# Routing one-hots four row tiles at a time, reciprocals in four pieces, and the shared expert's products dealt evenly over the attention steps

### What is the reference?

```python
xn = _layernorm(x)
# attention: holo_linear(x) = (x @ basis.T) @ (amp * cos(phase)).T, 32 harmonics
attn = softmax(einsum('bhqd,bhkd->bhqk', q, k) * scale)        # 16 heads, head_dim 64
out  = holo_linear(einsum('bhqk,bhkd->bhqd', attn, v) ...)
# experts
scores = softmax(x @ gate_w.T)
topk_w, topk_i = top_k(scores, 2)
topk_w = topk_w / (topk_w.sum(-1) + 1e-20) * 2.5
y = sum over e of combine[t, e] * (silu(x @ w_gate[e]) * (x @ w_up[e])) @ w_down[e]   # F = 1408
y = y + (silu(x @ sw_gate) * (x @ sw_up)) @ sw_down                                   # F = 2816
return x + attention(xn) + y
```

### What was edited?

The plan deals the items of the first half of the shared expert, its down products of row group 0 and 12 products of row group 2 evenly over the steps 1 to 132 (the steps with routing items left out), and the rest over the steps 133 to 255. The prefix sums over row tiles are made by TensorE in PSUM instead of a chain of 15 additions on VectorE. The one-hots of four row tiles are made by one instruction for each kind (`OHb`, `inT`) and two for the values `V`; eight matmuls then add up four row tiles in one bank, and VectorE reads it four times instead of sixteen. A head's reciprocal and its product are split into four pieces of 128 columns, one in each of the four steps after the head's end; in those five steps the routing pauses. The result of the last query block goes to a bank of `p_sc`.

```diff
-PX_STEP = 24
-OH_STEP = 40
+PX_STEP = 14
+OH_STEP = (31, 43, 53, 60)
+PIECES = 4
...
-def spread(items, first, last, into):
+def spread(items, steps, into):
 
     n = len(items)
     for k, it in enumerate(items):
-        into[first + (k * (last - first)) // n].append(it)
+        into[steps[(k * len(steps)) // n]].append(it)
 
 
 def fill_plan():
 
-
     plan = [[] for _ in range(NSTEP + 1)]
 
-    def gu(half):
+    def gu(half, cs, tgs):
         out = []
-        for c in range(NFS):
-            for tg in (2 * half, 2 * half + 1):
-                out += [("G", c, tg), ("U", c, tg)]
+        for c in cs:
+            for tg in tgs:
+                out += [("G", c, 2 * half + tg), ("U", c, 2 * half + tg)]
         return out
 
     def down(tg):
         return [("D", tg * 4 + tt, d, part) for tt in range(4) for d in range(2)
                 for part in range(3)]
 
-    spread(gu(0), 4, 110, plan)
-    spread(down(0), 110, 134, plan)
-    spread(down(1) + gu(1) + down(2), 134, 256, plan)
+    def down_with_result(tg):
+
+        t = tg * 4
+        if tg < 3:
+            return [("D", t, 0, 0), ("D", t, 0, 1), ("R", tg)] + down(tg)[2:]
+        return [("D", t, 0, 0), ("D", t, 0, 1), ("D", t, 1, 0), ("D", t, 1, 1), ("R", tg),
+                ("D", t, 0, 2), ("D", t, 1, 2)] + down(tg)[6:]
+
+    routed = (PX_STEP,) + OH_STEP
+    early = [s for s in range(1, 133) if s not in routed]
+    spread(gu(0, range(NFS), (0, 1)) + down(0) + gu(1, range(6), (0,)), early, plan)
+    spread(down_with_result(1) + gu(1, range(6), (1,)) + gu(1, range(6, NFS), (0, 1)) + down(2),
+           range(133, NSTEP), plan)
     plan[PX_STEP].append(("PX",))
-    for i in range(NT):
-        plan[OH_STEP + 3 * i].append(("OH", i))
-    for qb in range(3):
-
-        put = False
-        for s in range(64 * (qb + 1) + 2, NSTEP):
-            for k, it in enumerate(plan[s]):
-                if not put and (it[0] != "D" or it[2] == 0 or it[3] == 0):
-                    plan[s].insert(k, ("R", qb))
-                    put = True
-                    break
-            if put:
-                break
-    plan[NSTEP] = down(3)
-    plan[NSTEP].insert(2, ("R", 3))
+    for g, s in enumerate(OH_STEP):
+        plan[s].append(("OH", g))
+    for qb in (0, 2):
+        plan[64 * (qb + 1) + 7].insert(0, ("R", qb))
+    plan[NSTEP] = down_with_result(3)
...
+    def result_bank(qb):
+        return p_f[1][:, :] if qb < 3 else p_sc[:, 0:512]
+
     def bank_of(it):
+        if it == ("R", 3):
+            return 2
...
-                v.wait_ge(pe_done, M["pe", "item", ("PX",)])
-                own()
-                C.up()
-                v.tensor_copy(R_["tot"][:], p_f[0][:, 128:256]).then_inc(vec_done, 1)
-                C.up("evac", ("PX",))
-                v.tensor_copy(R_["rank"][:], p_f[0][:, 0:128]).then_inc(vec_done, 1)
-                C.up()
-                v.memset(R_["cum"][:, 0:8], 0.0).then_inc(vec_done, 1)
-                for i in range(1, NT):
-                    own()
-                    C.up()
-                    v.tensor_tensor(R_["cum"][:, i * 8:i * 8 + 8],
-                                    R_["cum"][:, i * 8 - 8:i * 8],
-                                    R_["tot"][:, i * 8 - 8:i * 8], ALU.add).then_inc(vec_done, 1)
-                    if i % 4 == 0:
-                        yield
-                own()
-                C.up()
-                v.tensor_tensor(E8["n"][:], R_["cum"][:, 120:128], R_["tot"][:, 120:128], ALU.add
-                                ).then_inc(vec_done, 1)
-                own()
-                C.up()
-                v.tensor_tensor(R_["rank"][:], R_["rank"][:], R_["cum"][:], ALU.add
-                                ).then_inc(vec_done, 1)
-
                 own()
                 C.up()
                 v.tensor_single_scalar(E8["ov"][:], E8["n"][:], 1024.0, ALU.is_gt
@@ -950,14 +942,17 @@
                 own()
                 C.up()
                 v.tensor_tensor(E8["ov"][:], E8["ov"][:], E8["t"][:], ALU.add).then_inc(vec_done, 1)
-                C.up()
-                v.memset(E8["vo"][:, 0:1], 0.0).then_inc(vec_done, 1)
-                yield
-                for e_ in range(1, E):
-                    own()
-                    C.up()
-                    v.tensor_tensor(E8["vo"][:, e_:e_ + 1], E8["vo"][:, e_ - 1:e_],
-                                    E8["ov"][:, e_ - 1:e_], ALU.add).then_inc(vec_done, 1)
+                own()
+                C.up()
+                v.scalar_tensor_tensor(
+                    before8.ap().rearrange("p (e f) -> p e f", f=8),
+                    earlier.ap().rearrange("p (e f) -> p e f", f=8), 0.0,
+                    bass.AP(E8["ov"], 0, [[8, 128], [0, 8], [1, 8]]), ALU.is_lt, ALU.mult
+                ).then_inc(vec_done, 1)
+                own()
+                C.up()
+                v.tensor_reduce(E8["vo"][:], before8.ap().rearrange("p (e f) -> p e f", f=8),
+                                AX, ALU.add).then_inc(vec_done, 1)
...
-                for i in range(NT):
+                for g in range(len(OH_STEP)):
+                    if g >= 2:
+                        yield OH_STEP[g - 2] + 1
+                        v.wait_ge(pe_done, M["pe", "item", ("OH", g - 2)])
                     for k in range(2):
-                        b_, s_, w_ = ("b1", "s1", "w1") if k == 0 else ("b2", "s2", "w2")
-                        o = (2 * i + k) % 4
-                        if i >= 2:
-                            v.wait_ge(pe_done, M["pe", "item", ("OH", i - 2)])
+                        b_, s_ = ("b1", "s1") if k == 0 else ("b2", "s2")
+                        o = 2 * (g % 2) + k
                         own()
                         C.up()
-                        v.tensor_single_scalar(OHb[o][:], R_["iotaR"][:], c[b_][:, i:i + 1],
-                                               ALU.is_equal).then_inc(vec_done, 1)
-                        vals = (float(i), lop1[:, :], c[w_][:, i:i + 1],
-                                c["wb1" if k == 0 else "wb2"][:, i:i + 1],
-                                c["wc1" if k == 0 else "wc2"][:, i:i + 1])
-                        for q, val in enumerate(vals):
-                            C.up("onehot", i)
-                            v.tensor_scalar(V[o][:, q * NTILE:(q + 1) * NTILE],
-                                            R_["iotaR"][:, 0:NTILE], c[s_][:, i:i + 1], val,
-                                            ALU.is_equal, ALU.mult).then_inc(vec_done, 1)
-                    if i:
-                        v.wait_ge(pe_done, M["pe", "item", ("OH", i - 1)])
-                        own()
-                        C.up("evac", ("OH", i - 1))
-                        if i == 1:
-                            v.tensor_copy(accT[:], p_f[1][:, 0:400]).then_inc(vec_done, 1)
-                        else:
-                            v.tensor_tensor(accT[:], accT[:], p_f[1][:, 0:400], ALU.add
-                                            ).then_inc(vec_done, 1)
-                    yield OH_STEP + 3 * i
-                v.wait_ge(pe_done, M["pe", "item", ("OH", NT - 1)])
-                own()
-                C.up("evac", ("OH", NT - 1))
-                v.tensor_tensor(accT[:], accT[:], p_f[1][:, 0:400], ALU.add).then_inc(vec_done, 1)
-                yield
+                        v.tensor_tensor(
+                            OHb[o].ap().rearrange("p (i r) -> p i r", i=4),
+                            bass.AP(R_["iotaR"], 0, [[128, 128], [0, 4], [1, 128]]),
+                            bass.AP(c[b_], 4 * g, [[16, 128], [1, 4], [0, 128]]),
+                            ALU.is_equal).then_inc(vec_done, 1)
+                        C.up()
+                        v.tensor_tensor(
+                            inT[k].ap().rearrange("p (i t) -> p i t", i=4),
+                            bass.AP(R_["iotaR"], 0, [[128, 128], [0, 4], [1, NTILE]]),
+                            bass.AP(c[s_], 4 * g, [[16, 128], [1, 4], [0, NTILE]]),
+                            ALU.is_equal).then_inc(vec_done, 1)
+                        yield
+                        for h in range(2):
+                            own()
+                            C.up("onehot", g)
+                            v.tensor_tensor(
+                                V[o][:, h * 10 * NTILE:(h + 1) * 10 * NTILE].rearrange(
+                                    "p (i q t) -> p i q t", i=2, q=5),
+                                bass.AP(inT[k], 2 * h * NTILE,
+                                        [[4 * NTILE, 128], [NTILE, 2], [0, 5], [1, NTILE]]),
+                                bass.AP(VL[k], (4 * g + 2 * h) * 5,
+                                        [[NT * 5, 128], [5, 2], [1, 5], [0, NTILE]]),
+                                ALU.mult).then_inc(vec_done, 1)
+                            yield
+                yield OH_STEP[-1] + 1
...
-                if it[0] in ("PX", "OH"):
-                    return
```

(62 more changed lines are left out.)

### What does the profiler show before the change?

How to read it: one execution, slowest core, us unless ns; L and a number is a source line. 1 busy time by engine, 2 the same in 40 slices (tenths; PEclk the granted TensorE clock), 3 DMA queues, 4 the chain that set the end, 5 groups by cost and what they waited for, 6 DMA issues and landing times.

```text
span 1722.8 us, 31801 instructions; the slowest of 8 cores (1674.4 to 1722.8 us)
## 1 busy us (share of the span) xinstructions
PE 1432.1 (83%) x11870; PEld 760.7 (44%) x11962; DVE 610.1 (35%) x1106; ACT 872.2 (51%) x807; POOL 370.1 (21%) x317
## 2 busy tenths in 40 slices
PE   2464887777789999999989997999999999899854
PEld 1232222222223333333323346685867759577544
DVE  6644345445542212333322221232322223233344
ACT  2444775555577757776766704342423324243254
POOL 3452000000000000000130003334332334323344
PEclk9856898889899999999999999999999999999855
DMA  5462577655689212443423626899989889995300
GB/s 135 101 145 76 103 159 159 106 103 114 134 160 144 74 50 74 50 45 37 48 47 67 142 86 121 169 138 168 167 145 193 129 171 166 162 186 99 50 2 2
DMA packets 152659, 190.64 MB, mean 111 GB/s; under 512 B 27700, under 2 KB 121908, under 8 KB 150464
## 3 DMA queue, kind: packets, MB, share of 16 engines
q0 software_dynamic: 85632, 123.61, 46.4%
q1 hardware_dynamic: 58560, 63.97, 12.9%
q10 hardware_dynamic: 8320, 1.05, 0.4%
HBM read 270.04 MB, written 158.33 MB: 249 GB/s over the span
## 4 chain that ended last, share of the span: by engine, by line
PE 74%; DVE 11%; ACT 5%; issue 5%; DMA 1%; POOL 1%; another core or an unknown queue 1%; DVEq 0%; POOLq 0%; ACTq 0%; SPq 0%
PE p_f L1571 17%; PE p_sc L1704 13%; PE p_f L1600 9%; PE p_f L1733 6%; PE p_sc L1617 5%; PE p_pv L1631 4%; ACT Pt L1377 3%; PE p_pv L1704 3%; PE p_sm L1704 3%; PE p_f L1674 3%; PE p_sm L1635 3%; PE p_pv L1733 2%; PE p_sm L1733 2%; DVE sum_t L1253 2%; DVE hT L1285 1%
## 5 line engine op out<-in xcount | busy, mean ns | idle before, releaser
L1377 ACT ACTIVATE Pt<-p_sc,bias 128x2048 bf16<-128x2048 f32 x256 | 503.6, 1967 | 256.3 <-PE p_sc L1617 250.0
L1571 PE MATMUL p_f<-xnT,gring 128*128 128x512 bf16 x1408 | 359.2, 402 | 36.3 <-DVE accT L1054 23.2
L1571 PEld LDWEIGHTS p_f<-xnT,gring 128*128 128x128 bf16 x1408 | 129.7, 102 | 219.3 <-issue 104.1
L1285 DVE TENSOR_TENSOR hT<-sg,p_sc 128x512 bf16<-128x512 bf16 x152 | 104.6, 688 | 211.3 <-PE p_sc L1704 143.4
L598 POOL DMA_INDIRECT out<-y,idxG x80 | 125.3, 1567 | 218.9 <-ACT y L1411 189.4
L1600 PE MATMUL p_f<-Dw,hS 128*128 128x512 bf16 x704 | 166.3, 382 | 0.3
L1704 PE MATMUL p_sc<-xT,wG 128*128 128x0 bf16 x1216 | 140.0, 254 | 24.2 <-issue 9.9
L444 POOL DMA_DIRECT2D gring<-sw_gate x22 | 19.6, 892 | 622.1 <-PE p_f L1571 516.7
L1400 ACT ACTIVATE sg<-p_sc 128x512 bf16<-128x512 f32 x152 | 90.3, 597 | 111.2 <-PE p_sc L1704 71.0
L1704 PE MATMUL p_sc<-xT,wU 128*128 128x0 bf16 x1216 | 140.0, 253 | 7.0 <-issue 7.0
L547 POOL DMA_INDIRECT xg<-xn,idxG x80 | 81.0, 1012 | 293.8 <-PE p_f L1674 280.4
(11 more groups left out here) (269 smaller groups left out, 1565.9 us busy)
## 6 DMA issues: line engine op xcount, KB each, us to landing
wG<-w_gate POOLq DMA_DIRECT2D x8, 2816.0 KB
wU<-w_up POOLq DMA_DIRECT2D x8, 2816.0 KB
wD<-w_down POOLq DMA_DIRECT2D x8, 2816.0 KB
gring<-sw_gate POOLq DMA_DIRECT2D x22, 512.0 KB, 8.2
gring<-sw_up POOLq DMA_DIRECT2D x22, 512.0 KB, 11.5
kept_g<-zeros SPq DMA_DIRECT2D x4, 2816.0 KB, 12.7
kept_u<-zeros SPq DMA_DIRECT2D x4, 2816.0 KB, 12.2
kept_d<-zeros SPq DMA_DIRECT2D x4, 2816.0 KB, 16.2
```

Of the source, the lines that this page charges most:

```text
L1285: v.tensor_tensor(h_cols(hT, u, cf, blk), cols(u, sg[k % 2]), cols(u, p_gu[k % 3][1]), ALU.mult).then_inc(vec_done, 1)
L1377: s.activation(Pt[st % 2][:, :], p_sc[:, :], AF.Exp, scale=0.125, bias=bias[:]).then_inc(act_done, 1)
L1571: mm = t.matmul(p_f[m][:, :], gring[k % 3][:, w0:w0 + 128], xnT[:, kc * T + tg * 512: kc * T + tg * 512 + 512], start=(kc == 0), stop=(kc ...
```

### How fast was the old version?

| | |
|---|---|
| median of 3 runs | 1724.66 us |
| the profiled execution | 1724.39 us |
| its span (slowest core) | 1722.8 us |
| spans of the 8 cores | 1674.4 to 1722.8 us |
| TensorE matmul busy | 1432.1 us (83%) |
| ScalarE busy | 872.2 us (51%) |
| VectorE busy | 610.1 us (35%) |
| mean granted TensorE clock, slowest core | 0.913 |

### Faster or slower?

The kernel now needs 6.0% less time.

The changed kernel takes 1618.74 us, the median of 4 runs (1612.52 to 1631.66), against 1734.88 us (1719.96 to 1745.5) before: ratio 0.9398, 95% interval 0.937 to 0.9425, so 6.0% faster. The profiled execution's spans are 1567.4 to 1615.4 us over the eight cores. Its length is taken core by core, from the start of the first to the start of the last of the 256 exponentials, as the median of the 8 cores of the profiled execution. By this measure it took 819.2 us before and 725.4 us after. The time from the start of the last exponential to the end stayed: 706.8 us before, 705.8 us after.

A forecast was written before the change was run, and what follows sets the result against it. TensorE bounds the kernel where the change acts, but VectorE holds the attention stage above that bound. Steps 677 us, cold start 12, waits and clock 25 give 714 us against 827; with 2 us more, 1,610, put at 1,615 us, range 1,590 to 1,655.

The forecast's parts named there:

- VectorE, and not TensorE's work, held the early steps: Attention stage, 160 to 500 us: head ends and one-hot pairs on VectorE delay fill banks; 23.2 us of TensorE's idle time.
- The pace of the early steps: Attention stage, first 111 steps (160 to 500 us): 3.06 us a step, TensorE busy 257 of 340 us, clock 0.88.
- undisturbed step: Attention stage: 2.70 us, from 1.83 us for one fill product and 0.88 us for scores, values and sums.
- both the rounds and the volume: Routing: ten operations of about 0.32 us per one-hot pair hold bank 1; sixteen rounds become four, 15-link sum to TensorE.
- some 20 steps that had no product: Attention stage: steps ending with ScalarE's exponential (1.98 us in the chain); the even deal fills them and splits two-product steps.
- The sum for the stage: Attention stage after the change: 677 us for 256 steps, plus 12 us and 25 us, 714 us; 113 us less than 827.
- The cold term: Start of the attention stage: 12 us added for the cold first steps.
- The term for waits: Attention stage: 25 us added for remaining waits and clock.
- the 115 us forecast: Whole kernel: 113 us from the attention stage and 2 us from its end, taken off the median to give 1,610 us.
- The strongest way to no gain: Early weight loads beside 34 MB of zeros: 22 loads each 4 us late, 1.7 us more in clock; about 1,740 us.

### Why was the prediction right?

**The outcome.** 1,615 us was forecast, in a range of 1,590 to 1,655, and 1618.74 us measured. The main cause is that VectorE no longer holds the fill banks: in the attention stage the new routing alone, without the pieces and the even deal, brought 53 of the 94 us by which the stage shortened (819.2 to 766.2 us, median core), dividing the reciprocals 16 us more, and the even deal 25 us. With the old deal put back the changed kernel took 0.9612 of the time before, with the whole reciprocals 0.9488, as it is 0.9398.

**That VectorE, and not TensorE's work, held the early steps: right.** The 23.2 us and 4.2 us that products waited for the sum of the one-hots are gone, and the granted clock from 160 to 500 us rose from 0.88 to 0.96. Of the 100 us by which the stage's window shrank on the slowest core, 72 us are idle time of TensorE and 28 us its busy time for nearly the same matmuls. A wait costs twice here, once itself and once in the lower clock: eight matmuls behind one took 3.57 us, elsewhere 1.83 us.

**The pace of the early steps: misread.** The forecast put 111 steps, at 3.06 us each, before 500 us. The trace of the kernel before has 94 exponentials there, 3.55 us for a step, and the changed kernel's has 116, 2.88 us. Above the 2.70 us of an undisturbed step the early steps thus lost about 80 us and not 40. The forecast's sum didn't use this number, so it did no harm.

**What in the routing did it: the forecast named both the rounds and the volume, and both count.** With the sum only read ahead of the next one-hots, the stage shortened by 20 us; with VectorE's one-hots built four tiles at once but still multiplied in sixteen rounds, by 40 us; with four rounds, by 53 us. The order alone doesn't do it: with it, 7.4 us of waits for the sum and 10.9 us of one-hot products waiting for a free bank were left. How much of the second 20 us is volume (59.3 us of one-hot operations became 25.3) and how much the shorter prefix sum and the pauses of the routing after each head's end was not separated.

**The even deal: right in kind.** The forecast counted some 20 steps that had no product. There were 22, against 10 after, six of which have a routing item or a result instead; steps with two products fell from 14 to 2. TensorE's waits for the exponential fell from 44.5 to 16.7 us; with the old deal they are 45.8 us again.

**The sum for the stage: 11 us short, with two terms off.** 714 us was forecast from 165 us to the last values: 677 us for 256 undisturbed steps, 12 us for cold first steps, and 25 us for remaining waits and clock. It took 725 us (166.1 to 891.5 us), 48 us above the steps. The cold term was too large: with products from the second step on, the first eight matmuls took 2.93 us and not 1.83, and the next product came 3.81 us after them and not 2.70, which is about 1 us. So the waits and the clock took about 47 us where 25 us were forecast; that the sum missed by only 11 us is partly luck.

The term for waits had no room for a new one: TensorE stood 8.9 us for the first output block. The down products of the first row group now come 14 steps earlier, but their rows of `x` were still queued on SyncE behind the twelve zero writes. There the last two issues took 22.3 and 21.3 us, with the DMA engines over 0.9 busy, and the load 23.6 us; before the change none of the twelve took more than 0.6 us. With these loads ahead of the last three zero writes the stage took 712.2 us against 722.4 us of the changed kernel on the same chip. So this one wait, with its clock, is 10 us of the 22 us by which the term was short.

**The total came out closer than the stage.** By the ratio, 0.9398, the gain is 104 us, 11 us less than the 115 us forecast, like the stage. The total differs by only 4 us because the forecast was rounded up by 5 us, and because the ratio's base (1618.74 / 0.9398, or 1722 us) lies 2 us below the 1724.66 us that it started from. That closeness is luck.

**The strongest way to no gain: its premise came, its cost did not.** It said that denser traffic would make the shared expert's weights 4 us late, and that each late load would stop TensorE. The DMA engines did fill (0.87 busy from 160 to 500 us against 0.64), and the loads of that stretch landed in a median of 12.5 and 15.4 us against 8.6 and 12.7 us, 3 to 4 us later. But no wait of TensorE was for them. The traffic hit a load that had no slack left, the output rows.

### What carries over to other kernels?

An engine that is busy for only a third of the time can still set the pace: look at the longest stretch of its work between two releases of a buffer, read finished results ahead of building new ones, and build for several tiles in one instruction. A long operation that others wait behind can be worth cutting along its columns even when the pieces add up to more (here 3.81 us against 3.36 us, for 15 to 18 us of the stage). When work is moved earlier, look at every load that it needs and at what stands ahead of it in its queue, also at those that had dozens of steps of slack.

### What did the runs show of the hardware?

The issue of a zero write (2.8 MB) on SyncE's queue took 0.51 to 0.60 us for the first ten in the changed kernel and for all twelve before, but 22.3 and 21.3 us for the last two, with the DMA engines over 0.9 busy. The loads behind them on that queue were issued only after that. That a full queue held these issues is likely but not shown. A reciprocal of 512 columns took 3.36 us and one of 128 columns 0.95 us; four short ones cost 0.45 us more than the long one. A small `tensor_scalar` on 80 columns took 259 ns with one operand from memory and 315 to 340 ns with two.
